# Gate and token buffers of their own for every chunk in the last unit group, with bias and base terms placed at other steps

### What is the reference?

```python
xn = _layernorm(x)
# s: attention-like projections, then a gated feed-forward, all with 4-bit (NF4) weights and low-rank terms
x1 = xn + o
h = silu(lin(x1, codes_gu[0])) * lin(x1, codes_gu[1])      # I = 1792 hidden features
s = x1 + lin(h, codes_down)
# g: mixture of 2 of 3 experts, per token weights top_val
moe_out = sum over i of top_val[i] * (act_j(xn @ w1[j] + b1[j]) @ w2[j] + b2[j])
g = silu(moe_out)
return x + s * g                                            # 2 x 1024 tokens, 512 features
```

### Which lines change?

Each chunk `m` has its own gate and token buffers, put together from tiles that are free once the last unit is unpacked (`codes`, `term`, `stack`, `scl`, `suma`, `act32`); chunk 0 keeps the former ones. Their loads are issued early for chunk 0 and, for the chunks 1 to 3, when the last unit is ready. The bias operations of the chunks 0 to 2 are placed in the steps 1 to 3 of the third group's last chunk, those of chunk 3 in the first step of the last group; the base operations are placed in the fourth step of the third group's last chunk (chunk 0), in the second step of chunk 0 of the last group (chunk 1), and in the first two steps of chunk 1 (chunks 2 and 3). A step has at most one of these sets, eight operations. The base of a chunk is now four scalings and then four additions, where before the two alternated. In the last group the loops of VectorE and ScalarE are written out, and `hidden` has one more wait, for the `low` before it.

```diff
+        stack32 = stack[:, 0:6 * 2 * D].bitcast(F32).rearrange("p (n d) -> p n d", d=D)
+        fin_gates = [fin_g, codes[:, :, :].bitcast(F32), term[:, 0:SPC, :], stack32[:, 0:SPC, :]]
+        fin_tokens = [[(fin_x, 0, 4)], [(stack32, 4, 2), (scl, 0, 2)], [(scl, 2, 1), (suma, 0, 3)], [(act32, 0, 3), (term, SPC, 1)]]
...
-        BIAS_AT = [{1: (), 2: (0, 1, 2, 3), 3: ()}, {1: (3,), 2: (), 3: ()}]
-        GATE_AT = [{1: (), 2: (0, 1, 2, 3), 3: ()}, {1: (0, 1, 2, 3), 2: (), 3: ()}]
-        BASE_AT = [{1: (), 2: (), 3: (0, 1, 2, 3)}, {1: (), 2: (0, 1, 2, 3), 3: ()}]
+        BIAS_AT = {(2, 3, 1): 0, (2, 3, 2): 1, (2, 3, 3): 2, (3, 0, 1): 3}
+        GATE_AT = {(2, 3, 2): 0, (2, 3, 3): 1, (2, 3, 4): 2, (3, 0, 2): 3}
+        BASE_AT = {(2, 3, 4): 0, (3, 0, 2): 1, (3, 1, 1): 2, (3, 1, 2): 3}
...
-            for s in range(SPC):
-                load_m(s, s)
-                load_x_again(0, s)
-            sp.wait_ge(down_ps, SPC * NCH * (len(GROUPS) - 1))
-            sp.dma_start(last_g, m_store.rearrange("b s p d -> p (b s) d")[:, NST - SPC:NST, :]).then_inc(lm_in, 16)
-            sp.dma_start(last_x, x_chunks[NCH - 1, :, :, :]).then_inc(lx_in, 16)
-            with sp.Fori(0, NCH - 2) as c:
...
+            load_final(0)
+            sp.wait_ge(uready, 3 * UNITS)
+            for c in range(1, NCH):
+                load_final(c)
+            for c in range(NCH):
                 for s in range(SPC):
+                    sp.wait_ge(fout, SPC * c + s + 1)
+                    sp.dma_start(out.rearrange("(c p s) d -> c p s d", c=NCH, p=P)[c, :, s, :], tokens_of(c, s)).then_inc(stored[s], 16)
...
             def hidden(q, r):
+                if not (isinstance(q, int) and q == 0):
+                    vec.wait_ge(h_ready, q)
                 vec.wait_ge(up_ps, q + 1)
...
+            def base(c):
+
+                gate = fin_gates[c]
+                for s in range(SPC):
+                    t = SPC * c + s
+                    vec.wait_ge(fgate, t + 1)
+                    vector.scalar_tensor_tensor(acc[:, t, :], acc[:, t, :], 1.0 / WS, gate[:, s, :], ALU.mult, ALU.mult).then_inc(fscaled, 1)
+                vec.wait_ge(fx_in[c], 16 * len(fin_tokens[c]))
+                for s in range(SPC):
+                    t = SPC * c + s
+                    vec.wait_ge(fscaled, t + 1)
+                    vector.tensor_tensor(tokens_of(c, s), acc[:, t, :], tokens_of(c, s), ALU.add).then_inc(fbase, 1)
...
-                    if new is None:
-                        add_b2(c, batch, BIAS_AT[last][v], last)
-                        if isinstance(c, int) and not last:
-                            add_b2(c + 1, batch, (v - 1,), True)
-                        for s in BASE_AT[last][v]:
-                            base(c, s, last)
+                    if isinstance(c, int):
+                        if (g, c, v) in BIAS_AT:
+                            add_b2(BIAS_AT[g, c, v])
+                        if (g, c, v) in BASE_AT:
+                            base(BASE_AT[g, c, v])
...
-            with vec.Fori(0, NCH // B) as c:
-                body(g, c, False, 0)
-            body(g, NCH - 2, False, 1)
-            body(g, NCH - 1, True, 1)
+            for c in range(NCH):
+                body(g, c, c == NCH - 1)
```

More of the change, by code:

```diff
@@ L143, in build @@
         fin_x = reg_e[:, SPC * D:2 * SPC * D].rearrange("p (s d) -> p s d", s=SPC)
-        last_g = reg_c[:, 4 * 3 * PC:4 * 3 * PC + SPC * D].rearrange("p (s d) -> p s d", s=SPC)
-        last_x = reg_c[:, 4 * 3 * PC + SPC * D:4 * 3 * PC + 2 * SPC * D].rearrange("p (s d) -> p s d", s=SPC)
         lora_raw = [wa[:, 2, :], wa[:, 3, :], w3[:, 2, :], w3[:, 3, :]]
@@ L165, in build, with tokens_of @@
         ascl = sb("ascl", [P, KT, 3 * NB], F32)
+        stack32 = stack[:, 0:6 * 2 * D].bitcast(F32).rearrange("p (n d) -> p n d", d=D)
+        fin_gates = [fin_g, codes[:, :, :].bitcast(F32), term[:, 0:SPC, :], stack32[:, 0:SPC, :]]
+        fin_tokens = [[(fin_x, 0, 4)], [(stack32, 4, 2), (scl, 0, 2)], [(scl, 2, 1), (suma, 0, 3)], [(act32, 0, 3), (term, SPC, 1)]]
+        def tokens_of(c, s):
+            for tile, first, n in fin_tokens[c]:
+                if s < n:
+                    return tile[:, first + s, :]
+                s -= n
         ident = sb("ident", [P, P], F32)
@@ L244, in build @@
         b2_in = sem("b2_in")
-        b2_half = [sem(f"b2_half{last}") for last in range(2)]
-        b2_added = [sem(f"b2_added{last}") for last in range(2)]
+        b2_half = sem("b2_half")
+        b2_added = sem("b2_added")
         lora_in = sem("lora_in")
@@ L290, in build @@
         down_read = sem("down_read")
[L292 to L295, removed]
+        fm_in = [sem(f"fm_in{c}") for c in range(NCH)]
+        fx_in = [sem(f"fx_in{c}") for c in range(NCH)]
         fgate = sem("fgate")
@@ L490, in _, with load_final @@
             sp.wait_ge(mix_stored, 16 * B)
[L492 to L501, removed]
+            def load_final(c):
+                sp.dma_start(fin_gates[c], m_store.rearrange("b s p d -> p (b s) d")[:, SPC * c:SPC * (c + 1), :]).then_inc(fm_in[c], 16)
+                s = 0
+                for tile, first, n in fin_tokens[c]:
+                    sp.dma_start(tile[:, first:first + n, :], x_chunks[c, :, s:s + n, :]).then_inc(fx_in[c], 16)
+                    s += n
             sp.wait_ge(x1_ps, 16)
@@ L741, in body @@
                         unit_step(new + c, slot_of(new) + c, k, e)
-                    if new is None:
-                        for s in GATE_AT[last][v]:
-                            act.wait_ge(b2_added[last], s + 1 if last else SPC * c + s + 1)
-                            gate = (last_g if last else fin_g)[:, s, :]
+                    if isinstance(c, int) and (g, c, v) in GATE_AT:
+                        m = GATE_AT[g, c, v]
+                        for s in range(SPC):
+                            act.wait_ge(b2_added, SPC * m + s + 1)
+                            gate = fin_gates[m][:, s, :]
                             nc.scalar.activation(gate, gate, ACT.Silu).then_inc(fgate, 1)
@@ L756, in _ @@
             high(0, 0)
-            for g in range(len(GROUPS)):
+            for g in range(len(GROUPS) - 1):
                 with act.Fori(0, NCH - 1) as c:
                     body(g, c, False)
-                body(g, NCH - 1, g == len(GROUPS) - 1)
+                body(g, NCH - 1, False)
+            for c in range(NCH):
+                body(len(GROUPS) - 1, c, c == NCH - 1)
         @block.vector
@@ L1122, in low @@
                 vector.tensor_tensor(hffn[:, r, 1, :], h32[:, r % 2, :], hffn[:, r, 0, :], ALU.subtract).then_inc(h_ready, 1)
-            def add_b2(c, batch, tiles, last):
-                gate = last_g if last else fin_g
-                for s in tiles:
-                    t = SPC * c + s
[L1129 to L1135, removed]
-                    t = SPC * c + s
-                    vec.wait_ge(b2_half[last], s + 1 if last else t + 1)
-                    vector.scalar_tensor_tensor(gate[:, s, :], b2rows[:, 2 * batch + 1, :], b2coef[:, 1, col(t, 1)], gate[:, s, :],
-                                                ALU.mult, ALU.add).then_inc(b2_added[last], 1)
@@ L1141, in base @@
-            def base(c, s, last):
-                t = SPC * c + s
[L1144 to L1153, removed]
@@ L1155, in output, with add_b2 @@
-            def output(c, it, s, last):
-                t = SPC * c + s
-                gate, tokens = (last_g, last_x) if last else (fin_g, fin_x)
+            def add_b2(c):
+                batch = c // (NCH // B)
+                gate = fin_gates[c]
+                vec.wait_ge(b2_in, 16 * 2 * B)
+                vec.wait_ge(fm_in[c], 16)
+                for s in range(SPC):
+                    t = SPC * c + s
+                    vector.scalar_tensor_tensor(gate[:, s, :], b2rows[:, 2 * batch, :], b2coef[:, 0, t:t + 1], gate[:, s, :],
+                                                ALU.mult, ALU.add).then_inc(b2_half, 1)
+                for s in range(SPC):
+                    t = SPC * c + s
+                    vec.wait_ge(b2_half, t + 1)
+                    vector.scalar_tensor_tensor(gate[:, s, :], b2rows[:, 2 * batch + 1, :], b2coef[:, 1, t:t + 1], gate[:, s, :],
+                                                ALU.mult, ALU.add).then_inc(b2_added, 1)
@@ L1158, in output, with body @@
+            def output(c, it, s):
+                t = SPC * c + s
                 vec.wait_ge(down_read, SPC * it + s + 5)
                 vec.wait_ge(fbase, t + 1)
-                vector.tensor_tensor(tokens[:, s, :], gate[:, s, :], tokens[:, s, :], ALU.add).then_inc(fout, 1)
-            def body(g, c, last, batch=None):
+                vector.tensor_tensor(tokens_of(c, s), fin_gates[c][:, s, :], tokens_of(c, s), ALU.add).then_inc(fout, 1)
+            def body(g, c, last):
                 first, n = GROUPS[g]
@@ L1192, in body @@
                         vec.wait_ge(down_ps, SPC * it + s + 1)
```

(13 more changed lines are left out.)

### What does the profiler show before the change?

One profiled execution on the slowest core, in us unless ns is written; L12 is line 12 of the kernel. 1 busy time (PEld: TensorE's weight loads), 2 busy tenths in 40 slices (PEclk: granted clock), 3 DMA queues, 4 the chain that ended last, 5 costly groups with the idle time before them and its releaser, 6 DMA issues.

```text
span 747.2 us, 10950 instructions
## 1 busy us (share of the span) xinstructions
PE 698.5 (93%) x3478; PEld 327.5 (44%) x3478; DVE 551.3 (74%) x953; ACT 404.1 (54%) x657; POOL 9.5 (1%) x10
## 2 busy tenths in 40 slices
PE   3697789999999999999999999999999999999884
PEld 2343344444444445445544444444444444434332
DVE  6786578998998984787776668677776762286897
ACT  5486869688956756567657445354544531122121
POOL 0000210000000000000000000000000000000000
PEclk9999999999999999999999999999999999999998
DMA  6640064531215211312221111121111500305511
GB/s 232 223 131 14 16 86 155 195 103 29 78 59 173 83 60 29 84 37 67 65 66 48 56 56 28 56 57 57 34 50 56 197 1 0 113 0 169 168 45 69
DMA packets 31206, 60.68 MB, mean 81 GB/s; under 512 B 4880, under 2 KB 5008, under 8 KB 30736
## 3 DMA queue, kind: packets, MB, share of 16 engines
q1 hardware_dynamic: 30016, 54.69, 23.2%
q0 software_dynamic: 1152, 5.52, 3.0%
HBM read 51.81 MB, written 8.39 MB: 81 GB/s over the span
## 4 chain that ended last, share of the span: by engine, by line
PE 79%; DVE 11%; issue 4%; ACT 4%; DMA 1%; DVEq 0%; SPq 0%; ACTq 0%
PE ps L1223 25%; PE ps L1225 24%; PE ps L1224 24%; PE ps L1362 2%; DVE reg_a L1147 1%; DVE suma L902 1%; DVE reg_e L1138 1%; PE ps L1405 1%; DVE reg_e L1194 1%; PE ps L1278 1%; DMA reg_b<-in_w 1%; ACT term L565 1%; DVE bst L784 1%; DVE reg_e L1133 1%; DVE reg_d L1117 1%
## 5 line engine op out<-in xcount | busy, mean ns | idle before, releaser
L565 ACT ACTIVATE term<-codes,tbias 128x512 f32<-128x512 int32 x290 | 190.2, 715 | 5.3 <-DVE suma L902 5.1
L1223 PE MATMUL ps<-reg_b,reg_c 128*128 (+1 forms) x448 | 169.8, 379 | 0.0
L1224 PE MATMUL ps<-reg_b,reg_c 128*128 (+1 forms) x448 | 169.8, 379 | 0.0
L1225 PE MATMUL ps<-reg_b,reg_c 128*128 (+1 forms) x448 | 169.8, 379 | 0.0
L902 DVE SCALAR_TENSOR_TENSOR suma<-term,suma 128x512 f32<-128x512 f32 x174 | 119.4, 686 | 15.8 <-ACT term L565 11.6
L1117 DVE SCALAR_TENSOR_TENSOR reg_d<-ps,reg_d 128x512 f32<-128x512 f32 x56 | 38.6, 690 | 102.3 <-PE ps L1225 93.0
L719 ACT ACTIVATE reg_d<-reg_d 128x512 f16<-128x512 f32 x56 | 35.4, 631 | 118.1 <-DVE reg_d L1117 118.1
L1223 PE MATMUL ps<-reg_c,reg_d 128*128 128x512 f16 x224 | 85.0, 379 | 7.3 <-DVE reg_e L1194 7.3
L1225 PE MATMUL ps<-reg_c,reg_d 128*128 128x512 f16 x224 | 84.9, 379 | 0.0
L1224 PE MATMUL ps<-reg_c,reg_d 128*128 128x512 f16 x224 | 84.9, 379 | 0.0
L715 ACT ACTIVATE reg_d<-ps 128x512 f32<-128x512 f32 x56 | 33.2, 593 | 65.5 <-PE ps L1225 65.5
(11 more groups left out here) (162 smaller groups left out, 891.6 us busy)
## 6 DMA issues: line engine op xcount, KB each, us to landing
codes<-in_unit_codes SPq DMA_DIRECT2D x42, 256.0 KB, 2.7
scl<-in_unit_scales SPq DMA_DIRECT2D x84, 128.0 KB, 3.0
reg_b<-in_w SPq DMA_DIRECT2D x7, 1024.0 KB, 6.7
codes<-in_attn_codes SPq DMA_DIRECT2D x16, 256.0 KB, 3.1
m_store<-reg_c POOLq DMA_DIRECT2D x2, 2048.0 KB, 9.0
reg_c<-in_x SPq DMA_DIRECT2D x3, 1024.0 KB, 8.0
reg_e<-m_store SPq DMA_DIRECT2D x12, 256.0 KB, 5.1
reg_e<-in_x SPq DMA_DIRECT2D x12, 256.0 KB, 5.4
```

Source lines behind the costliest of these rows:

```text
L565: nc.scalar.activation(term[:, e, :], codes_k, ACT.Relu, bias=tbias[:, ws, e:e + 1], scale=NF4_TERMS[e][0] * (WS if ws else 1.0)).then_inc ...
L1223: mm(dst, stationary(0), moving(0), start=first, stop=False)
L1224: mm(dst, stationary(0), moving(1), start=False, stop=False)
L1225: return mm(dst, stationary(1), moving(0), start=False, stop=last)
```

### How fast was the old version?

| what | before |
|---|---|
| median of 3 runs | 750.25 us (748.92 to 750.82) |
| the profiled execution: time, span | 748.92 us, 747.2 us |
| TensorE (PE) busy | 698.5 us (93%) |
| VectorE (DVE) busy | 551.3 us (74%) |
| ScalarE (ACT) busy | 404.1 us (54%) |
| granted TensorE clock, mean | 0.994 |
| chain that ended last | PE 79%, DVE 11%, issue 4%, ACT 4% |

### What happened to the run time?

Run time went down by 1.7%.

The changed kernel takes 736.78 us (median of 4 runs, 735.63 to 738.45) against 749.59 us of the kernel before beside it (4 runs, 748.29 to 750.82): 0.9831 of its time, 95% interval 0.9801 to 0.9861, or 12.8 us less. The profiled execution took 735.63 us, with a span of 734.0 us.

What follows compares the result with a forecast made beforehand. The prediction took TensorE to bound the last two groups, except at the last group's chunk ends, where it waits for VectorE. Terms -8.8, -4.0 and +0.9 us summed to -11.9 us, giving 738.4 us, between 736.2 and 742.0.

Steps and rivals of the forecast that it cites:

- The chunk ends, -8.8 us: Last group: the three chunk ends, where TensorE waits for VectorE's down-bank reads behind eight base operations, should no longer stall: -8.8 us.
- The end, -4.0 us: After the last hidden tile: the first bank read, no longer behind a base, waits only 2.6 + 0.65 us: -4.0 us.
- The third group's last additions, +0.9 us: End of third group: chunk 0's base ahead of the additions; VectorE 2 us late, 5.4 us later to the banks: +0.9 us.
- The loads: From 614 us on: six loads of 1 MB, 5.4 and 7.4 us each even one after the other, land before use.
- The forecast's way to a slower end: Loads issued together land three times later, VectorE stands some 35 us at chunk 2's bias: about 773 us; slower, chance 0.03.

### Why the prediction came out right, and which term was off

The main cause: TensorE could not go on at the end of a chunk of the last group before VectorE had read the four down banks. VectorE came to these reads late, behind eight base operations and behind a hidden tile that ScalarE had held up, and it put an output operation ahead of the third and of the fourth read. The change leaves no base in front of the reads, so all four are done before TensorE needs the first bank (at the first chunk end by 666.75 us, with the next down product at 668.58). From the second step of the first chunk to the last hidden tile the kernel before took 78.73 us for nine steps that take 69.93 us undisturbed; the changed kernel runs at the undisturbed 7.77 us a step (seven steps in 54.39 us), and its end, from the last hidden tile on, fell from 14.75 to 10.77 us. What each placement of the changed kernel lost, by its trace:

| the changed kernel, but | lost at chunk ends and on hidden tiles | the end, from the last hidden tile | median |
|---|---|---|---|
| nothing moved | 0 (seven steps) | 10.77 us | 736.78 us |
| bias in step 1, base in step 2 of the own chunk | 0 | 14.30 us | 739.66 us |
| base sets alone put back to step 3 (last chunk: step 2) | 3.3 us | 14.29 us | 743.77 us |
| bias, silu and base put back (last chunk: bias whole in step 1) | 9.6 us | 14.26 us | 750.34 us |
| the kernel before itself | 8.8 us | 14.75 us | 749.59 us |

**The chunk ends, -8.8 us: right in size, with part of the cause named.** The prediction forecast that the three chunk ends would stall no more. Measured: 8.69 us, net of the third group's additions. It put the stall down to the eight base operations alone; that the rest of it went too was not part of its reasoning, as bias and silu moved along with the base. TensorE of the kernel before at its first chunk end (the last matmul ahead of the down products, and those that begin the product in the first, the third and the fourth bank) shows where the time went:

```profile
668.84 0.38 PE L1225 MATMUL ps<-reg_b,reg_c 128*128 x1
670.41 0.39 PE L1223 MATMUL ps<-reg_c,reg_d 128*128 128x512 f16 x1 [1.19 <-DVE reg_e L1194]
...
672.21 0.39 PE L1223 MATMUL ps<-reg_c,reg_d 128*128 128x512 f16 x1 [0.33 <-DVE reg_e L1194]
...
673.41 0.39 PE L1223 MATMUL ps<-reg_c,reg_d 128*128 128x512 f16 x1 [0.38 <-DVE reg_e L1194]
```

By the starts, with 0.215 us from one matmul to the next, TensorE lost 1.36 us ahead of the first bank and 1.04 us ahead of the third and the fourth. The 1.04 us come from the output operations between the reads, and they count only where the reads are late. With the base sets alone put back a chunk end costs 1.11 us, nearly all of it at these two banks. The third group's additions in the changed kernel start as late after their hidden tile (6.80 us, against 6.81 us for the reads in that run) and cost 0.05 us: they read the four banks one behind the other. Whether reading all banks ahead of the outputs would do in place of moving the base was not run. With bias and silu put back too a chunk end costs 2.00 us: the silu of the gate waits for the bias, and the next hidden tile's silu, behind it on ScalarE, lets that tile start 8.67 us after the one before instead of 7.77. The rest of the 2.4 us of the first two chunk ends of the kernel before (25.73 us a chunk) fits the order of the base, as does the end, 14.75 us there and 14.26 us with all sets put back but the base in fours. There four scalings alternated with the additions that need them:

```profile
664.35 0.69 DVE L1147 SCALAR_TENSOR_TENSOR reg_a<-reg_a,reg_e 128x512 f32 x1
665.07 0.69 DVE L1153 TENSOR_TENSOR reg_e<-reg_a,reg_e 128x512 f32<-128x512 f32 x1
665.68 0.69 DVE L1147 SCALAR_TENSOR_TENSOR reg_a<-reg_a,reg_e 128x512 f32 x1
666.40 0.69 DVE L1153 TENSOR_TENSOR reg_e<-reg_a,reg_e 128x512 f32<-128x512 f32 x1
```

(VectorE of the kernel before in order of time, start and duration.) The changed kernel's VectorE does them four and four:

```profile
639.70 2.49 DVE L1145 SCALAR_TENSOR_TENSOR reg_a<-reg_a,reg_e 128x512 f32<-128x512 f32 x4
642.11 2.49 DVE L1150 TENSOR_TENSOR reg_e<-reg_a,reg_e 128x512 f32<-128x512 f32 x4
644.51 2.48 DVE L1183 TENSOR_TENSOR reg_a<-ps,reg_a 128x512 f32<-128x512 f32 x4
```

An addition that needs the operation right in front of it starts 0.72 us after that one's start, one that doesn't 0.60 us; eight operations take 5.32 us alternating (664.35 to 669.67, the next operation's start) and 4.81 us in fours (639.70 to 644.51). The Trainium skill, page "Perfetto Trace Analysis", section "DVE / Act Engine Instruction (TENSOR_ADD, Activation, etc)", says that the recorded end is the moment when all bytes are confirmed as written and the engine sends its semaphore update; the trace agrees, as the dependent operation starts 0.03 us behind the recorded end of 0.69 us and the independent one 0.09 us ahead of it. The third chunk end of the kernel before cost 3.97 us (27.28 us from 705.17 to 732.45), with the last chunk's first six bias operations spread over its steps as well: its first read comes 17.50 us after the hidden tile of step 2 (705.17 to 722.67), against 15.95 us in the first chunk (653.72 to 669.67). The share of these operations was not run by itself.

**The end, -4.0 us: right.** The prediction said that the first read would wait only for the down products, about 3.3 us after the last hidden tile instead of 7.3. It came after 3.18 us, and the end is 3.98 us shorter. With the base sets alone put back, so that the last one stands ahead of the reads again, or with each chunk's sets in its own steps 1 and 2, the end is 3.5 us longer.

**The third group's last additions, +0.9 us: mis-sized, and the term that was off.** The prediction had VectorE come to these additions 2 us late, and 5.4 us later still for chunk 0's base, so that TensorE would wait. In fact a bias set with its hidden tile takes 7.29 us (615.70 to 622.99 to 630.28) of a 7.77 us step, so VectorE catches up half a microsecond in each step and is on time again at the hidden tile at 637.71 us; and the base set, in fours, takes 4.81 us and not 5.4. The additions start at 644.51, which is 4.87 us later than in the kernel before (640.17, less the 0.53 us between the two traces), not some 7.4. TensorE in the changed kernel:

```profile
644.99 0.38 PE L1217 MATMUL ps<-reg_b,reg_c 128*128 x1
645.26 0.39 PE L1215 MATMUL ps<-reg_c,reg_d 128*128 128x512 f16 x1
```

The first down product follows the matmul in front of it after 0.27 us, where 0.22 is the usual distance. The additions cost about 0.05 us. The first bank is thus read just in time, so 7.4 us would, as an estimate from these rows, have cost about 2.6 us: the 0.9 us was too large because the lateness was, and too small for the lateness it assumed. The 0.8 us between 0.9 and 0.05, and 0.7 us for the kernel before having run at 749.59 us beside the changed one where the sum began at 750.25, make up 1.5 of the 1.6 us between the 738.4 us predicted and the 736.78 us measured; the rest is less than the runs of one kernel differ (735.63 to 738.45).

**The loads: right.** The 6 MB for chunks 1 to 3, issued together, were to land ahead of their use. The three gates took 5.5, 10.4 and 13.6 us; the one with the least to spare, chunk 1's, landed near 619 us and was wanted at 624.98, and chunk 2's landed near 625 to 626 us and was wanted at 632.26. The forecast's way to a slower end, chunk 2's gate near 669 us, did not come about.

**What the change did not need.** Doing the sets early, in the third group's idle chunk, pays only at the end, by making room to do the last chunk's sets ahead of it. With every set in its own chunk, bias in step 1 and base in step 2, no chunk end waits and the kernel takes 739.66 us. The buffers, early loads and written-out loops by themselves give nothing that shows (750.34 us with all sets put back). That the placement needs buffers of their own was not tried; the trace of the kernel before speaks for it, as the shared gate buffer is loaded from 672.28 us on, after the reads, and bias starts at 681.44, in the second step.

### What carries over to other kernels?

An engine with time to spare can still hold up another by the order of its work: VectorE was busy for 74% of the kernel before, and yet each chunk end waited, since eight operations stood between the last hidden tile and the reads that free TensorE's banks, and two more between the reads. Put side work into steps in which the next release isn't due, and check that it fits the step with what it shares it with; what waits for it on a third engine (here a silu) can hold up the main chain as well. Size a stall by the period of a repeating step, not by the sum of recorded waits.

### What did the runs show of the hardware that had not been expected?

- The recorded waits are too short. TensorE's waits for the reads in the kernel before add up to 7.3 us, and the period shows 8.8. A matmul here is recorded as 0.38 us long while the next starts 0.215 us after it, so each of the nine waits is counted from a recorded end some 0.16 us late: 9 x 0.16 makes about 1.5 us.
- Executions differ in a part whose work the change leaves as it was. The hidden tile that starts at 284.26 us in the kernel before starts at 283.72 us in the changed one, 0.5 us earlier, and from there to the third group's last chunk the two take the same time: 331.97 us (284.26 to 616.23) before, 331.98 us (283.72 to 615.70) after. The kernel with the base sets alone put back started the same stretch at 285.94 us and took 331.97 us. So the one more wait in each hidden tile costs nothing that can be seen, and the time of a stretch tells more than the time from the start.

The start of this stretch, the hidden tile on VectorE, in the kernel before and then in the changed kernel:

```profile
284.26 0.69 DVE L1117 SCALAR_TENSOR_TENSOR reg_d<-ps,reg_d 128x512 f32<-128x512 f32 x1 [1.93 <-PE ps L1225]
```

```profile
283.72 0.69 DVE L1116 SCALAR_TENSOR_TENSOR reg_d<-ps,reg_d 128x512 f32<-128x512 f32 x1 [1.93 <-PE ps L1217]
```
